# A state-space layer: dt's remainder in the idle bank of sums, and another order of a batch's small work

### What does this kernel compute?

```python
u = silu(conv(xi)); dt = softplus(dt_raw + b_dt)      # (B, L, 512)
dA = exp(einsum('bld,dn->bldn', dt, A))
dBu = einsum('bld,bln->bldn', dt * u, Bm)
h[t] = dA[t] * h[t-1] + dBu[t]                        # scan over 512 tokens
y[t] = einsum('bdn,bn->bd', h[t], C[t])
y = (y + u * Dp) * silu(z)
out = einsum('bld,ed->ble', y, W_out); return x + out
```

### What was edited?

The middle value of dt's remainder no longer lies in the bank of f_ps that PE filled for dt, but in the bank of y_ps that the tile will sum into later; the f_ps bank is free once ACT has read it. A new semaphore, dt_made, says that dt is complete. ACT writes the value after the product with z of two tiles earlier, and PE starts a tile's sums after dt_made. On DVE, the first step of dt and the product with z now stand between the scan and the product with C where the slot's unit has that product on DVE; behind the scan where POOL has it. SCHEDULE is a new table.

```diff
--- before.py
+++ after.py
@@ -1624,14 +1624,14 @@
 POOL_UNITS = tuple(q for q in range(NU) if q % NP in (1, 3, 5))
 
 SCHEDULE = {
-    1: [("dt", 1, 0)], 2: [("out_a", 0, -1)], 3: [("out", 0, -1)], 4: [("out_a", 1, -1)], 5: [("out", 1, -1)],
-    6: [("conv_a", 0, 1), ("final", 0, 0)], 7: [("conv", 0, 1)], 8: [("dt", 2, 0), ("load", 0, 2)], 9: [("conv_a", 1, 1)], 10: [("conv", 1, 1), ("ln", 0, 2)],
-    11: [("xi", 2, 1), ("ln", 1, 2)], 12: [("xi", 3, 1), ("ln", 2, 2)], 13: [("z", 0, 1), ("ln", 3, 2), ("newton", 0, 2)], 14: [("conv_a", 2, 1), ("final", 1, 0), ("rsqrt", 0, 2)],
-    15: [("conv", 2, 1)], 16: [("dt", 3, 0)], 17: [("conv_a", 3, 1), ("norm_r", 0, 2)], 18: [("conv", 3, 1)], 19: [("silu_u", 0, 1)],
-    20: [("norm_h", 0, 2)], 21: [("z", 1, 1)], 22: [("xd", 0, 1), ("final", 2, 0)], 23: [("z", 2, 1)], 24: [("scr", 0, 1), ("z", 3, 1), ("bb", 0, 1), ("bb", 1, 1)],
-    25: [("dt", 0, 1), ("bb", 2, 1), ("cb", 0, 1)], 26: [("tr", 0, 2), ("tr", 1, 2), ("bb", 3, 1), ("cb", 1, 1)], 27: [("bb", 4, 1), ("cb", 2, 1)],
-    28: [("silu_z", 0, 1), ("bb", 5, 1), ("cb", 3, 1)], 29: [("bb", 6, 1), ("cb", 4, 1)], 30: [("xi", 0, 2), ("final", 3, 0), ("bb", 7, 1), ("cb", 5, 1)],
-    31: [("xi", 1, 2), ("cb", 6, 1), ("cb", 7, 1)],
+    0: [], 1: [("out_a", 0, -1), ("out", 0, -1)], 2: [("out_a", 1, -1)], 3: [("out", 1, -1)], 4: [("ln", 0, 2)], 5: [("conv_a", 0, 1)], 6: [("ln", 1, 2)],
+    7: [("conv", 0, 1), ("final", 0, 0), ("ln", 2, 2)], 8: [], 9: [("dt", 2, 0), ("conv_a", 1, 1), ("conv", 1, 1)], 10: [("newton", 0, 2), ("xi", 2, 1)],
+    11: [("xi", 3, 1), ("ln", 3, 2)], 12: [("rsqrt", 0, 2)], 13: [], 14: [], 15: [("conv_a", 2, 1), ("conv", 2, 1), ("final", 1, 0)], 16: [], 17: [("dt", 3, 0)],
+    18: [("conv_a", 3, 1), ("norm_r", 0, 2), ("conv", 3, 1)], 19: [], 20: [("silu_u", 0, 1)], 21: [], 22: [("norm_h", 0, 2), ("z", 0, 1)],
+    23: [("final", 2, 0), ("xd", 0, 1)], 24: [("dt", 0, 1), ("scr", 0, 1), ("z", 1, 1), ("bb", 0, 1), ("z", 2, 1), ("bb", 1, 1)], 25: [("bb", 2, 1), ("cb", 0, 1)],
+    26: [("z", 3, 1), ("tr", 0, 2), ("bb", 3, 1), ("tr", 1, 2), ("cb", 1, 1)], 27: [("bb", 4, 1), ("cb", 2, 1)], 28: [("bb", 5, 1), ("silu_z", 0, 1), ("cb", 3, 1)],
+    29: [("xi", 0, 2), ("bb", 6, 1), ("cb", 4, 1)], 30: [("xi", 1, 2), ("bb", 7, 1), ("cb", 5, 1), ("final", 3, 0)],
+    31: [("cb", 6, 1), ("cb", 7, 1), ("dt", 1, 1), ("load", 0, 3)],
 }
 MOVED = {24: [("norm_h", 0, 2)], 25: [("z", 0, 1), ("z", 1, 1)], 26: [("z", 2, 1), ("z", 3, 1)], 27: [("tr", 0, 2), ("tr", 1, 2)], 31: [("xi", 0, 2)]}
 LATER = [task for at in MOVED for task in MOVED[at]] + [("xi", 1, 2), ("silu_z", 0, 1)]
@@ -1670,7 +1670,7 @@
         f_ps = ctx.enter_context(nc.psum_tensor("mb_f_ps", [P, 2, T], F32))
 
         names = """prep a_exp x_stored const_set x_loaded stats_done a_made ln_done rs_ready
-                   newton norm_ready h_ready f_ready hT_hi_ready z_ready u_ready scr_written ex_steps ex_ready dt_steps dtu_ready
+                   newton norm_ready h_ready f_ready hT_hi_ready z_ready u_ready scr_written ex_steps ex_ready dt_steps dt_made dtu_ready
                    da_ready dbu_ready scan_done hc_ready hp_ready y_summed yg_ready"""
         S = {q: sem("mb_" + q) for q in names.split()}
         f_used = [sem(f"mb_f_used{r}") for r in range(2)]
@@ -1776,7 +1776,7 @@
                     for kind, i, m in tasks(s - 4):
                         if kind == "dt":
                             v = ND * m + i
-                            emptied(pool, "dt", i, m)
+                            pool.wait_ge(S["dt_made"], v + 1)
                             wait(pool, S["dbu_ready"], NP * (v - 1))
                             pool.tensor_tensor(dtu[:, i % 2, :], dt[:, i % 2, :], u[:, m % 2, i, :], ALU.mult).then_inc(S["dtu_ready"], 1)
                         if kind == "newton":
@@ -1808,7 +1808,7 @@
                         v, p = q // NP, q % NP
                         d = v % ND
                         if p == 0:
-                            emptied(act, "dt", d, v // ND)
+                            act.wait_ge(S["dt_made"], v + 1)
                         if q > 1:
                             if by_pool(q - 2):
                                 act.wait_ge(S["scan_done"], q - 1)
@@ -1879,16 +1879,16 @@
                             act.activation(xd[:, :], f[0:XR], ACT.Identity, bias=xd_one[:, :]).then_inc(used, 1)
                         if kind == "dt":
                             v = ND * m + i
-                            f, _ = filled(act, "dt", i, m)
-                            if v:
-                                emptied(act, "dt", (v - 1) % ND, (v - 1) // ND)
+                            f, used = filled(act, "dt", i, m)
+                            wait(act, S["dt_made"], v)
                             act.activation(ex[:, :], f, ACT.Abs).then_inc(S["ex_steps"], 1)
                             wait(act, S["dtu_ready"], v - 1)
-                            act.activation(dt[:, i % 2, :], f, ACT.Relu)
+                            act.activation(dt[:, i % 2, :], f, ACT.Relu).then_inc(used, 1)
                             act.wait_ge(S["ex_steps"], 2 * v + 1)
                             act.activation(ex[:, :], ex[:, :], ACT.Exp, scale=-1.0).then_inc(S["ex_steps"], 1)
                             act.wait_ge(S["ex_steps"], 2 * v + 2)
-                            act.activation(f, ex[:, :], ACT.Identity, bias=fix[:, 2:3])
+                            wait(act, S["yg_ready"], v - 1)
+                            act.activation(y_ps[:, v % 2, :], ex[:, :], ACT.Identity, bias=fix[:, 2:3])
                             act.activation(lg[:, :], ex[:, :], ACT.Ln, bias=fix[:, 2:3]).then_inc(S["ex_ready"], 1)
 
             @block.vector
@@ -1897,6 +1897,19 @@
                 dve.wait_ge(S["a_exp"], 1)
                 dve.tensor_scalar(a_neg[:, :, :], a_neg[:, :, :], -1.0, None, ALU.mult).then_inc(S["prep"], 1)
                 dve.wait_ge(S["const_set"], 5)
+
+                def between(s):
+                    for kind, i, m in tasks(s - 3):
+                        if kind == "dt":
+                            v = ND * m + i
+                            dve.wait_ge(S["ex_ready"], v + 1)
+                            y = y_ps[:, v % 2, :]
+                            dve.scalar_tensor_tensor(y, y, -1.0, ex[:, :], ALU.add, ALU.subtract).then_inc(S["dt_steps"], 1)
+                        if kind == "final":
+                            v = ND * m + i
+                            dve.wait_ge(S["y_summed"], tile_summed[v])
+                            dve.wait_ge(S["z_ready"], m + 1)
+                            dve.tensor_tensor(u[:, m % 2, i, :], y_ps[:, v % 2, :], z[:, v % 5, :], ALU.mult).then_inc(S["yg_ready"], 1)
 
                 for s in SLOTS:
                     if (q := unit(s)) is not None:
@@ -1911,31 +1924,27 @@
                             dve.tensor_tensor_scan(hp[:, t % 3, :, :].rearrange("p j t -> p (j t)"), da, add, 0.0, ALU.mult, ALU.add).then_inc(S["scan_done"], 1)
                         else:
                             dve.tensor_tensor_scan(da, da, add, 0.0, ALU.mult, ALU.add).then_inc(S["scan_done"], 1)
+                            between(s)
                             if q // NP % ND == 0:
                                 dve.wait_ge(cb_loaded[p], 16 * (q // NU + 1))
                             if t > 1:
                                 dve.wait_ge(S["y_summed"], summed[next(v for v in range(q - 1, -1, -1) if not by_pool(v) and turn(v) == t - 2)])
                             dve.wait_ge(S["scan_done"], q + 1)
                             dve.tensor_tensor(hc[:, t % 2, :, :], da_ps[:, r, :, :], cbc[:, 2 * p:2 * p + 2, :], ALU.mult).then_inc(S["hc_ready"], 1)
+                    if unit(s) is None or by_pool(s):
+                        between(s)
                     for kind, i, m in tasks(s - 3):
-                        if kind == "final":
-                            v = ND * m + i
-                            dve.wait_ge(S["y_summed"], tile_summed[v])
-                            dve.wait_ge(S["z_ready"], m + 1)
-                            dve.tensor_tensor(u[:, m % 2, i, :], y_ps[:, v % 2, :], z[:, v % 5, :], ALU.mult).then_inc(S["yg_ready"], 1)
                         if kind == "tr":
                             f, used = filled(dve, "tr", i, m)
                             dve.wait_ge(S["hT_hi_ready"], 2 * m + i + 1)
                             dve.tensor_tensor(hT_lo[:, i, :], f, hT_hi[:, i, :], ALU.subtract).then_inc(used, 1)
                         if kind == "dt":
                             v = ND * m + i
-                            dve.wait_ge(S["ex_ready"], v + 1)
-                            f, used = filled(dve, "dt", i, m)
-                            dve.scalar_tensor_tensor(f, f, -1.0, ex[:, :], ALU.add, ALU.subtract).then_inc(S["dt_steps"], 1)
+                            y = y_ps[:, v % 2, :]
                             dve.wait_ge(S["dt_steps"], 2 * v + 1)
```

(5 more changed lines are left out.)

### What did one profiled run look like?

How to read it: one execution, slowest core, us unless ns; L and a number is a source line. 1 busy time by engine, 2 the same in 40 slices (tenths; PEclk the granted TensorE clock), 3 DMA queues, 4 the chain that set the end, 5 groups by cost and what they waited for, 6 DMA issues and landing times. The chain is left out here.

```text
span 2292.2 us, 32862 instructions
## 1 busy us (share of the span) xinstructions
PE 1935.2 (84%) x9910; PEld 1137.1 (50%) x9910; DVE 1672.8 (73%) x2326; ACT 1244.2 (54%) x2642; POOL 1428.9 (62%) x1164
## 2 busy tenths in 40 slices
PE   2499999999864999937989898989898988569998
PEld 1234444444334999923444444444444433257776
DVE  4488778887645556512999999999999999555654
ACT  1066666666743333336777777777777575223222
POOL 7334345443342444413999999999999999444444
PEclk9699999999866999969999999999999998879989
DMA  3554545544143544414040404040404040101110
GB/s 81 104 110 91 112 99 116 119 113 121 53 153 108 105 71 78 69 33 157 0 148 19 148 19 148 19 148 19 149 19 148 10 148 10 60 7 37 37 37 19
DMA packets 231218, 185.60 MB, mean 81 GB/s; under 512 B 148729, under 2 KB 201601, under 8 KB 231058
## 3 DMA queue, kind: packets, MB, share of 16 engines
q1 hardware_dynamic: 216178, 162.61, 25.6%
q0 software_dynamic: 13296, 17.77, 4.5%
q10 hardware_dynamic: 1584, 3.24, 0.5%
HBM read 134.07 MB, written 49.49 MB: 80 GB/s over the span
## 5 line engine op out<-in xcount | busy, mean ns | idle before, releaser
L1769 POOL TENSOR_TENSOR mb_dbu<-mb_dtu,mb_bbc 128x1024 f32<-128x1024 f32 x256 | 600.5, 2362 | 40.6 <-DVE mb_hp L1911 34.4
L473 ACT ACTIVATE ex_plain<-at_t_ps 128x512 f32<-128x512 f32 x512 | 289.8, 595 | 175.9 <-PE at_t_ps L851 174.2
L1913 DVE TENSOR_TENSOR_SCAN mb_da_ps<-mb_da_ps,mb_dbu 128x1024 f32<-128x1024 f32 x160 | 365.5, 2284 | 12.7 <-ACT mb_da_ps L1819 12.6
L1951 PE MATMUL mb_y_ps<-mb_hc,lw_ident 128*128 128x512 f32 x640 | 324.4, 632 | 44.6 <-DVE mb_hc L1919 44.6
L610 DVE TENSOR_REDUCE at_mx<-at_s_ps 128x2 f32<-128x1024 f32 x256 | 311.1, 1219 | 47.3 <-PE at_s_ps L860 45.8
L860 PE MATMUL at_s_ps<-ex_w 48*128 48x512 f32 x512 | 225.5, 502 | 37.7 <-DVE at_mx L610 24.6
L851 PE MATMUL at_t_ps<-ex_w 64*128 64x512 f32 x512 | 220.0, 487 | 13.7 <-ACT ex_plain L473 7.0
L1775 POOL TENSOR_TENSOR mb_hp<-mb_hp,mb_cbc 128x1024 f32<-128x1024 f32 x96 | 226.4, 2359 | 0.0
L1951 PEld LDWEIGHTS mb_y_ps<-mb_hc,lw_ident 128*128 128x128 f32 x640 | 123.9, 199 | 199.6 <-issue 126.6
L1211 POOL DMA_INDIRECT x<-m_o,m_xs x71 | 113.7, 1602 | 173.4 <-DMA x<-m_o,m_xs 107.7
L1911 DVE TENSOR_TENSOR_SCAN mb_hp<-mb_da_ps,mb_dbu 128x1024 f32<-128x1024 f32 x96 | 218.8, 2280 | 3.0 <-ACT mb_da_ps L1819 3.0
(11 more groups left out here) (322 smaller groups left out, 4121.6 us busy)
## 6 DMA issues: line engine op xcount, KB each, us to landing
mb_bbc<-mb_scr SPq DMA_DIRECT2D x64, 512.0 KB, 6.0
mb_cbc<-mb_scr SPq DMA_DIRECT2D x64, 512.0 KB, 6.3
ex_w<-at_scr SPq DMA_DIRECT2D x384, 64.0 KB, 2.3
m_xs<-rt_rows SPq DMA_DIRECT2D x71, 129.0 KB, 2.2
at_scr<-at_qk_hi SPq DMA_DIRECT2D x32, 256.0 KB
at_scr<-at_qk_lo SPq DMA_DIRECT2D x32, 256.0 KB
at_xin<-in_x SPq DMA_DIRECT2D x32, 128.0 KB, 2.2
ex_plain<-in_x SPq DMA_DIRECT2D x8, 512.0 KB
```

Of the source, the lines that this page charges most:

```text
L473: act.activation(probs[:, c, h, :], t_ps[:, k % 2, :], ACT.Exp, scale=SCALE).then_inc(exp_done, 1)
L1769: pool.tensor_tensor(dbu[:, q % 3, :, :], dtu_2, bbc[:, 2 * p:2 * p + 2, :], ALU.mult).then_inc(S["dbu_ready"], 1)
L1913: dve.tensor_tensor_scan(da, da, add, 0.0, ALU.mult, ALU.add).then_inc(S["scan_done"], 1)
L1951: last = pe.matmul(y_ps[:, v % 2, :], ident[:, :], src[:, j, :], start=False, stop=(q == tile_last[v] and j == 1))
```

### What were the times without the change?

| what | value |
|---|---|
| time, median of 3 | 2298.32 us (2295.58 to 2298.99) |
| profiled execution | 2294.01 us, span 2292.2 us |
| one batch in the middle (the product with z of tile 0 starts at 1224.78 and at 1339.58 us) | 114.8 us |
| busy over the span | PE 84%, DVE 73%, POOL 62%, ACT 54% |
| ACT: SiLU of u, from 1265.14 us | table load 1.28, activation 1.91, table load 1.28 us |
| DVE idle before the products with z of tiles 0, 1, 2, 3 (from 1224.78 us) | 1.66, 0, 0, 1.35 us |
| DVE idle before the second scan after the start of the SiLU of u (1271.09 us) | 1.67 us |
| DVE, the three steps of dt (1231.12, 1231.83, 1232.56 us) | 0.68, 0.69, 0.69 us |

### What happened to the run time?

Faster: a run takes 1.8% less time than it did.

The changed kernel takes 2256.94 us (median of 4, 2255.66 to 2263.51) against 2298.65 us, a ratio of 0.9824 (95% interval 0.9800 to 0.9848), 41.7 us less. The profiled execution took 2255.67 us, its span is 2253.9 us instead of 2292.2. The busy time is nearly the same (POOL 1427.3 us against 1428.9, DVE 1663.5 against 1672.8), so most of the time came out of waits.

The account below looks back on a forecast made before the run. DVE was taken to set the pace, with POOL allowing about 40 us. Terms of 11, 10 and 13 us made 34; a third expected back as new waits left 24, so 2274 us, range 2257 to 2292.

Parts of the forecast that it names:

- the predicted sum of 34 us: State-space stage, eight batches: 11 us from the product with z, 10 from the SiLU of u, 13 from filled gaps.
- DVE sets the pace, since POOL's waits end at its scans: State-space stage: DVE taken as the limit, as POOL's main idle time, 34.4 us in 38 waits, ends at DVE's scans.
- the ceiling: State-space stage: POOL, busy 110.13 of 115 us, allows about 5 us a batch, 40 us in all.
- The product with z of tile 0 moves one unit later and so loses its wait, 11 us: DVE, tile 0: one more scan of 2.28 us ahead covers its 1.66 us wait for PE; 11 of 17.4 us go.
- The SiLU of u moves, 10 us: ACT, from between units 21 and 22 to 22 and 23: DVE's wait falls from 1.67 to some 0.4 us.
- Short operations in the gap between scan and product, 13 us: DVE: products with z and first dt steps fill the gap before the product with C, 1.6 us a batch.
- A third comes back as new waits: State-space stage: with three engines this close, a third of the 34 us returns as waits, leaving 24 us.
- the two causes named: Sources of new waits: exp and log of dt ahead of a DVE product; PE's larger lumps of convolution and output.
- The strongest rival: ACT's dt ends after the scan, stopping DVE 1 us or more in 32 tiles; 45 us lost, near 2309 (slower: 0.06).

### Why was the prediction half right?

**The main cause.** The remainder of softplus, which makes the step sizes dt, no longer lies in the PSUM bank that TensorE (PE) fills next. Before, PE stood 6.7 us in each of six batches, 40.0 us in all, because the bank came free only after VectorE's (DVE's) third step of dt; its granted clock fell to 0.50 in that pause, and it came late with the sums. DVE waited for those, and GpSimd (POOL), which makes the scans' input dbu and may run only a few units ahead, waited for DVE. How much of this is the pause and how much the lower clock was not separated. With this part of the change alone the kernel took 2270.27 us against 2296.68, 26.4 us less. The new order alone made it 38.6 us slower (2335.32 us), since it puts a projection right behind dt in the bank that dt held; on top of the bank it brings another 13.1 us. Short operations of DVE put into the gap between a scan and its product bring 0.2 us more by the medians. The prediction put nothing down for the bank.

**Forecast and size.** 2274 us was predicted, 2256.94 us measured, just under the lower edge of 2257. The direction was right; the gain was 41.7 us instead of 24. (A third off the predicted sum of 34 us leaves 23, not 24; that changes nothing here.)

**"DVE sets the pace, since POOL's waits end at its scans" held before, not after.** Before, POOL waited 38.7 us, all for DVE, and DVE never for POOL. After, POOL waits 2.3 us and DVE 5.4 us for POOL. POOL's own work does not shrink: from the first to the last dbu, less its waits, it needs 864.5 us before and 862.1 after, so 36.4 of the 38.8 us by which the stage shrank (903.2 to 864.4) are its waits. The prediction had the ceiling in hand (POOL busy 110.13 us of 115, about 40 us to win) and used it only to say that it did not cut the sum off. It was the better estimate of the result: the change nearly reached it. That POOL sets the pace after was tested by taking four small operations a batch from it, 1.14 us together: a batch took 107.9 us instead of 109.0, and the kernel 2246.67 us, 10.3 less.

**"The product with z of tile 0 moves one unit later and so loses its wait, 11 us": the wait goes without the move.** With the old order and the product in its old place, the waits of DVE for PE there went from 17.4 to 0.2 us within the scans once dt's remainder lay elsewhere. Of the 17.4 us, 6.5 stood before tile 3, for which the step had nothing, and they went too. Whether the move alone would have done its part stays open: with the new order and the old bank these waits fell to 1.5 us, but there DVE waited 69.3 us for ScalarE (ACT) instead. The step failed at reading the waits of DVE alone. DVE waited for PE, and PE's own list of waits had the cause in its first line, 40.0 us for DVE's dt. The prediction never asked what made PE late. It treated the new bank as neutral, and that was the 26 us part. The tables' slots pointed at it too: dt of tile 0 in slot 25, two transposes in slot 26, two banks, and DVE's steps of dt in slot 28.

**"The SiLU of u moves, 10 us" held in mechanism and nearly in size.** With the SiLU put back one slot, DVE's waits for ACT grew from 3.3 to 15.8 us and the kernel to 2264.12 us, 7.2 us more. The forecast of a remaining wait of 0.4 us was right (the longest is 0.5). The term was too large because POOL's lead over DVE swallows a part: 12.5 us of DVE's waits became 8.4 of POOL's.

**"Short operations in the gap between scan and product, 13 us" was not worth anything here.** The gap is real, a dependent product starts 2.39 us after its scan and an independent operation 2.18 to 2.20. Filling it even saved DVE 9.0 us of its own time over the stage (849.9 us without its waits, against 858.9). But with all else as in the changed kernel and the gaps open, it took 2257.15 us. DVE had the room: POOL is busy 109.43 us of 110, DVE 106.8. The term was added to the others as if one engine set the pace from first to last; once the bank and the order have taken DVE's waits, POOL's work is the limit and the savings on DVE no longer count.

**"A third comes back as new waits" did not happen.** Two errors of opposite sign met in the sum of 34 us: the bank was left out (26.4 us), and terms were added that the ceiling or the bank already held. The discount was a guess. No row showed a wait that the change would create: ACT's exp and log of dt, put ahead of a product of DVE, ended in time in the scans, with no wait for them in the list. The one new wait of DVE, 5.4 us for POOL, is the sign of POOL's limit and not of either of the two causes named. The strongest rival (each dt step stops DVE 1 us or more, 2309 us) failed at the same point.

The Trainium skill, Perfetto Trace Analysis, section Optimization Strategy, says of a gap that repeats through a stretch of a kernel that there may be too few buffers for the next tile. It says so of the engine that should be saturated; here the gap of 6.7 us that repeated in six batches was on PE, which was busy 105.48 of 115 us where POOL had 110.13, and it cost time on the way to DVE and POOL. The Trainium skill, Perfetto Trace Analysis, section Identifying the Most-Contended Engine, says to go by the highest occupancy, which for these engines is a fair measure of how close they are to their limit. This trace agrees: POOL had the highest share in the stage before the change (110.13 of 115 us), and its work is the floor on which the changed kernel lies.

### What carries over to other kernels?

When an engine waits for another, open the other's list of waits before pricing the wait: a scratch value left in a shared PSUM bank can hold up an in-order engine for the whole chain of its reader, and everything queued behind. Take as the ceiling the idle time of the busiest engine (here 38.7 us), not the sum of the savings on the engine that waits; savings past it are worth next to nothing. A gain of several parts is then not additive: here the bank alone gave 26.4 us, the order alone lost 38.6 us, and the whole gave 41.7. A reordering can depend on a buffer coming free earlier: alone it can be a loss.

### What did the runs show of the hardware?

- A pause of PE costs more than its length. In each of the six pauses of 6.67 us the granted clock fell to 0.50 (1.2 GHz). Behind the one at 1292 us the next four sums took 3.62 us and those behind 2.70 us instead of 1.88, and four transposes 1.11 us instead of 0.66: 3.0 us on top of the pause. Over the six pauses it was 1.4 to 3.0 us. The length of one pause alone does not tell: in the kernel with the bank alone a pause of 1.33 us at 1278 us left the clock at 1.00, and 12 us later it fell, after a stretch in which PE was busy 3.41 us of 6 with pauses of 1.29 and 1.81 us, and four sums took 3.15 us. PE's stretches there, with the columns of the busy times, and those sums:

```profile
1276.00:1279.00 3.00, 1.92 (x7) 0.71 (x6) 3.00 (x3) 2.20 (x5) 3.00 (x2) 1.00 0.98 326
1285.00:1291.00 6.00, 3.41 (x11) 1.51 (x9) 5.90 (x5) 4.20 (x6) 5.92 (x4) 1.00 0.92 294
1291.00:1297.00 6.00, 5.49 (x12) 3.10 (x13) 5.90 (x4) 5.13 (x9) 6.00 (x3) 0.72 0.67 239
1291.51 3.15 PE L1959 MATMUL mb_y_ps<-mb_hc,lw_ident 128*128 128x512 f32 x4 [1.81 <-DVE mb_hc L1932]
```

  The Trainium skill, TensorE: Matmul & The Clock Gate, section Part 1: The HAM clock gate, has the same two levels and puts the fall down to how busy PE has been; these rows agree.
- On DVE a product that waits for the scan just ahead of it starts 2.39 us after that scan's start, an independent operation 2.18 to 2.20 us. The Trainium skill, VectorE: DVE Perf Modes, section The DRAIN you can't avoid, says of a chain of copies that the semaphore costs nothing extra; for this pair, where the product reads what the scan wrote, the dependent start is 0.2 us later, and the measurement decides.
- POOL's products dbu did not slow down when DVE stood less: the median dbu took 2359 ns before and 2360 ns after, with DVE busy 106.8 us of 110 beside it, where before it was 108.21 of 115.
